# A decoder layer on eight cores: the order of remainders, spectra and block matrices

### What is the reference?

```python
xp = x @ Wp + bp
h = scan(sigmoid(log_neg_lambdas), xp * B_param)          # along the sequence
out = (h @ C) @ Wo + bo
x = layernorm(x + layernorm(out + x) * gamma + beta)

Q, K, V = x @ wq, ctx @ wk, ctx @ wv                      # 16 heads of 32
corr = irfft(rfft(Q) * conj(rfft(K)))                     # along the sequence
top_vals, top_idx = top_k(corr, 5)
w = softmax(top_vals)
out = sum(w[i] * roll(V, top_idx[i] % 32) for i in range(5))   # inside a head
x = layernorm(x + out @ wo)
...                                                       # experts, last norm
```

### What was edited?

The change moves calls in the lists of GpSimd, ScalarE and VectorE; none is added or removed but two waits on GpSimd. On GpSimd, the shifted input of sequence 0 and its root go ahead of the first half of the value weights, which then waits for the state remainder of sequence 1; the shifted input of sequence 1 comes after the context remainder; the output weight comes after the spectrum remainder of sequence 0, and the second encoder half after the sum of sequence 1 and its spectrum remainder. On ScalarE, the key spectra of sequence 1 go ahead of the output weight, and the second encoder half and the spectrum of sequence 1 are rounded later and earlier. On VectorE, the scan of sequence 1 comes after `gathered(0)` and `centred(0)`, the context remainders after the products of sequence 0, and `lags(0)` and `blocks(0)` after the products of sequence 1.

```diff
--- before.py
+++ after.py
@@ -457,29 +457,31 @@
 
                 weight("wk0")
                 weight("wk1")
-                weight("wv0")
                 pool.wait_ge(s["attn_ln_in"], 16)
                 pool.wait_ge(s["x_in0_last"], 16)
                 shifted(0)
                 root(0)
+                pool.wait_ge(s["h_lo"], 2)
+                weight("wv0")
+                root(1)
                 weight("wv1")
-                root(1)
-                shifted(1)
                 root(3)
                 pool.wait_ge(s["ctx_lo"], 2)
+                shifted(1)
                 weight("wq0")
                 weight("wq1")
                 root(4)
                 weight("idft")
                 prepared()
-                weight("wo")
                 real_part(0)
 
                 pool.wait_ge(s["sp_lo"], 2)
                 pool.wait_ge(s["x1_lo"], TT * B)
+                weight("wo")
                 weight("enc0")
+                real_part(1)
+                pool.wait_ge(s["sp_lo"], 4)
                 weight("enc1")
-                real_part(1)
                 pool.wait_ge(s["x1"], B * TT)
                 pool.wait_ge(s["pool_lo"], pool_at("enc1"))
                 pool.wait_ge(s["sp_re"], 2)
@@ -700,17 +702,17 @@
                 prepared()
                 turned_rounded()
                 first_norm(1)
+                key_spectra(1)
                 weight("wo")
-                key_spectra(1)
                 act.wait_ge(s["out_made"], B * TT)
                 weight("enc0")
-                weight("enc1")
                 spectrum(0)
                 keys_real(1)
                 query_spectra(1)
                 keys_imaginary(1)
+                weight("enc1")
+                spectrum(1)
                 top_exp(0)
-                spectrum(1)
                 mixed(0)
                 values(1, 0)
                 values(1, 1)
@@ -1445,9 +1447,9 @@
                 summarised_at = summarised(z[0], 0)
                 scan_input(1)
                 rests("fxk_hi", "fxk_lo", 0, fx, DK[0])
-                scanned(1)
                 gathered(0, summarised_at)
                 centred(0)
+                scanned(1)
                 varied(0)
                 state_rest(1)
                 residual(0)
@@ -1460,20 +1462,20 @@
                 residual(1)
                 multiplied_real(0)
                 normed_rest(1)
-                turned_rests()
                 rests("fxk_hi", "fxk_lo", 2, fx, DK[1])
                 multiplied_imaginary(0)
                 imaginary_part(0)
+                turned_rests()
                 spectrum_rest(0)
                 rests("fxq_hi", "fxq_lo", 2, fx, DQ[1])
                 search(0)
                 multiplied_real(1)
-                hot_at = lags(0)
-                blocks(0, hot_at)
                 multiplied_imaginary(1)
                 imaginary_part(1)
+                hot_at = lags(0)
+                spectrum_rest(1)
+                blocks(0, hot_at)
                 block_matrix(0)
-                spectrum_rest(1)
                 search(1)
                 hot_at = lags(1)
                 mixed_rest(0)
```

### What does the profiler show before the change?

The page is one execution under the profiler, slowest core; times in us unless marked ns, Lnnn a source line. Parts: engine busy times, 40 slices in busy tenths (PEclk is TensorE's granted clock), DMA queues, the critical chain, the costliest instruction groups (busy, mean ns, idle before and its releaser), DMA issues.

```text
span 205.6 us, 2847 instructions; the slowest of 8 cores (202.8 to 205.6 us)
## 1 busy us (share of the span) xinstructions
PE 184.3 (90%) x1037; PEld 155.3 (76%) x1037; DVE 145.3 (71%) x286; ACT 117.4 (57%) x191; POOL 83.3 (41%) x63
## 2 busy tenths in 40 slices
PE   6969998798559999989999999899999999999930
PEld 4748758696448899968899889777788877888930
DVE  2568918895992998996984762479898784427883
ACT  3876292977915202525768984765977738542420
POOL 3004498698945939601110000623786700003341
PEclk9999999999978999999999999999999999999995
DMA  6897990293200779999200000000000000000012
GB/s 140 245 322 240 348 342 18 87 299 131 102 0 0 179 173 213 255 206 300 116 0 5 0 0 0 3 0 0 0 3 3 0 0 0 0 3 0 32 71 102
DMA packets 5106, 20.24 MB, mean 98 GB/s; under 512 B 610, under 2 KB 1314, under 8 KB 3876
## 3 DMA queue, kind: packets, MB, share of 16 engines
q1 hardware_dynamic: 4848, 19.93, 33.3%
q10 hardware_dynamic: 148, 0.10, 0.2%
q0 software_dynamic: 96, 0.03, 0.1%
HBM read 18.98 MB, written 1.05 MB: 97 GB/s over the span
## 4 chain that ended last, share of the span: by engine, by line
PE 50%; DVE 23%; POOL 7%; issue 6%; DMA 6%; ACT 4%; SPq 2%; POOLq 0%; DVEq 0%; ACTq 0%
PE bank L842 27%; PE bank L1011 11%; PE bank L832 7%; DMA wk_raw<-in_L_xattn_wk_dram 6%; DVE cT L1245 3%; PE bank L974 3%; POOL wk L442 2%; DVE stat L1572 2%; ACT x L623 1%; DVE bank L1332 1%; DVE stat L1275 1%; POOL rstd L433 1%; POOL xb L420 1%; POOL wv L442 1%; DVE y L1597 1%
## 5 line engine op out<-in xcount | busy, mean ns | idle before, releaser
L442 POOL TENSOR_TENSOR dec_lo<-dec_raw,dec_hi 128x2048 fp32r<-128x2048 f32 x2 | 9.2, 4602 | 31.1 <-DVE act L1245 23.4
L433 POOL TENSOR_TENSOR rstd<-var,mhalf 128x1 f32<-128x1 f32 x8 | 6.7, 832 | 31.0 <-DVE var L1578 31.0
L1011 PE MATMUL bank<-gT,enc_hi 128*128 128x256 f32 (+1 forms) x104 | 18.7, 310 | 0.3 <-ACT gT L532 0.3
L832 PE MATMUL bank<-wk,fx 128*128 128x512 f32 x48 | 13.3, 436 | 4.4 <-DVE fx L1245 4.4
L1245 DVE TENSOR_TENSOR act<-sig,act 128x512 fp32r<-128x512 f32 (+1 forms) x11 | 7.1, 643 | 12.9 <-ACT sig L732 12.8
L1011 PEld LDWEIGHTS bank<-gT,enc_hi 128*128 128x128 f32 x104 | 15.0, 191 | 1.4 <-DVE x L1414 0.6
L832 PEld LDWEIGHTS bank<-wk,fx 128*128 128x128 f32 x48 | 10.0, 212 | 7.1 <-DVE fx L1245 4.6
L842 PE MATMUL bank<-k,e1b 128*128 128x512 f32 (+1 forms) x36 | 13.4, 379 | 0.5 <-DVE k L1502 0.5
L1539 DVE SCALAR_TENSOR_TENSOR eh<-bank,eh 128x512 fp32r<-128x512 f32 x16 | 10.7, 686 | 3.4 <-ACT eh L760 3.4
L842 PE MATMUL bank<-k,e1a 128*128 128x512 f32 (+1 forms) x36 | 12.9, 367 | 0.0
L832 PE MATMUL bank<-cT,wv 128*128 128x256 f32 x96 | 12.0, 283 | 0.7 <-POOL wv L442 0.7
(11 more groups left out here) (239 smaller groups left out, 529.2 us busy)
## 6 DMA issues: line engine op xcount, KB each, us to landing
enc_raw<-in_L_ffn_enc_w_dram SPq DMA_DIRECT2D x2, 1024.0 KB, 11.1
e1a_raw<-in_L_ffn_e_w_dram SPq DMA_DIRECT2D x2, 1024.0 KB, 11.6
dec_raw<-in_L_ffn_dec_w_dram SPq DMA_DIRECT2D x2, 1024.0 KB, 16.1
cin<-in_ctx_dram SPq DMA_DIRECT2D x2, 512.0 KB, 11.8
wk_raw<-in_L_xattn_wk_dram SPq DMA_DIRECT2D x1, 1024.0 KB, 12.4
wv_raw<-in_L_xattn_wv_dram SPq DMA_DIRECT2D x1, 1024.0 KB, 18.1
wq_raw<-in_L_xattn_wq_dram SPq DMA_DIRECT2D x1, 1024.0 KB, 19.9
wo_raw<-in_L_xattn_wo_dram SPq DMA_DIRECT2D x1, 1024.0 KB, 22.4
```

Source lines behind the costliest of these rows:

```text
L433: nc.gpsimd.tensor_tensor(rstd2[:, k, i:i + 1], var2[:, k, i:i + 1], mhalf[:, 0:1], ALU.pow).then_inc(s["rstd2"], 1)
L442: nc.gpsimd.tensor_tensor(lo, raw, hi, ALU.subtract).then_inc(s["pool_lo"], 1)
L832: mm = nc.tensor.matmul(out, stationary(i), moving(j), start=(i, j) == passes[0] and n + k == 0, stop=(i, j) == passes[-1] and n + 1 == le ...
L1011: mm = nc.tensor.matmul(enc_bank(k, tokens)[:, tokens], enc[i][:, c, here], gT[:, j, c, tokens], start=(i, j, c) == (0, 0, 0), stop=j == 1 ...
```

### What were the times without the change?

| What | Value |
|---|---|
| device time, median of three executions | 208.84 us (208.39 to 223.43) |
| profiled execution, its own time | 207.38 us |
| span of the slowest core in it | 205.6 us (cores: 202.8 to 205.6) |
| mean granted TensorE clock, die 0 and die 1 (medians) | 0.983 and 0.977 of full speed |
| busy: TensorE matmul, VectorE, ScalarE, GpSimd | 184.3, 145.3, 117.4, 83.3 us |
| chain that ended last: TensorE, VectorE, GpSimd | 50%, 23%, 7% of the span |

### What was expected?

TensorE's waits, then from the second search VectorE's path to the second block matrix, were taken to bound the kernel. Savings of 4.35 + 1.4 + 0.3, about 6 us, less 0.6, gave 5.4 us saved: 203.4 us, between 201.3 and 206.3.

### Faster or slower?

Run time went down by 1.2%.

| What | Before | After |
|---|---|---|
| device time, median of four executions (lowest to highest) | 208.62 us (207.96 to 223.43) | 205.88 us (205.33 to 206.45) |
| profiled execution, its own time | 207.38 us | 206.0 us |
| span of the slowest core in it | 205.6 us (core 2) | 204.2 us (core 0) |
| spans of the cores | 202.8 to 205.6 us | 201.5 to 204.2 us |
| mean granted TensorE clock, die 0 and die 1 | 0.983 and 0.977 | 0.973 and 0.981 |

The ratio of after to before is 0.9876, with a 95% interval of 0.9847 to 0.9906, so the change saves 1.24% or 2.6 us. The ratio leaves out the one disturbed execution of before, 223.43 us.

A forecast was written before the change was run, and what follows sets the result against it.

The forecast's parts named there:

- the forecast's sum: On TensorE, 4.35 + 1.4 + 0.3, about 6 us; less 0.6 us for VectorE's first blocks, 5.4 us saved.
- The wait for the second sequence's key spectra: TensorE ahead of the second key products: the 4.35 us wait goes, and about 1.4 us more if products run at 5.9 us.
- The start: VectorE's 3.02 us wait for the root goes, TensorE's value products wait roughly a microsecond longer: 0.3 us net saved.
- The failed step: VectorE's first blocks, between spectrum rest and second search, beside GpSimd's second encoder half: 0.6 us taken off the saving.
- The less likely case: That overlap stretches first blocks and block matrix by up to 4.5 us: 207.5 us; chance 0.23 for within 2%.
- The rival account: Raised after the measurement, no chance given: VectorE's list, with first blocks ahead of the second search, sets TensorE's block-matrix wait.

### Why was the prediction wrong?

The time, 205.88 us, fell inside the forecast's range of 201.3 to 206.3 us, near its upper end, by the range's width and not by the forecast's sum: the forecast was 5.4 us saved, faster by over 2%, and 2.6 us were saved. The main cause is one collision: GpSimd's remainder for the second half of the encoder weights, 4.58 us long, holds a tiny product on VectorE for 4.36 us, and both block matrices come 4.2 us late. With that remainder moved behind both block matrices, GpSimd's fills ahead of it and VectorE's order as it was, the kernel took 201.92 us, 0.9718 of before where the change has 0.9876: 3.3 us, give or take 1 us, which covers the 2.8 us that were missing. That kernel saves 5.9 us, close to the forecast's sum of about 6 us on TensorE, from which it took off 0.6 us for the first blocks. With the remainder behind the first block matrix only, where it holds a later difference for about 1.1 us, the kernel took 203.19 us, 0.9754 of before.

- The wait for the second sequence's key spectra: right. The forecast was that TensorE would be rid of 4.35 us of wait there and 1.4 us of slow products. TensorE no longer waits, and the products went from 7.37 to 5.63 us. The reading of its cause fits as well: with GpSimd's output weight out of the way the two context remainders took 1.28 us for 5.77 us.
- The start, where the shifted input goes ahead of the value weights so that VectorE does not wait for the root: booked at 0.3 us net. With the moves of the shifted inputs, the roots, the value weights and the scan undone the kernel took 206.64 us, 0.9930 of before, for 0.9876 with them: near 1.1 us, give or take 0.9 us. The term was probably too small, but 0.3 us is not excluded. The forecast feared that TensorE would wait a microsecond longer for the second value half; that wait is 0.44 us on core 0 and 0.43 to 0.66 us on the eight cores. Three cores now wait 0.62 to 0.73 us for the first half too, so that the two together reach 1.39 us.
- The failed step: "I take 0.6 us off for that", for the first blocks beside the second encoder half. This term should have been some 3 us (the 3.3 us above). The forecast named the overlap and even a price for it of 4.5 us, but as the less likely case, and as a stretch that might happen. It follows from the new order. GpSimd starts that remainder as soon as the spectrum remainders are written, and VectorE, two short instructions later, comes to the product: 72.53 against 72.79 us. The product then is not slowed but held to the end, 4.36 us for 0.18 us, as the two context remainders were before, the second of which ended 0.55 us after GpSimd's instruction (58.12 against 57.57 us).
- The less likely case, nearly all given back: put at 207.5 us, though 208.84 us less the sum of 6.05 us and with 4.5 us given back is 207.3 us. It had the mechanism, and the hold of 4.36 us is close to its 4.5 us; but only about 3.3 us of it reached the end, and the time was 205.88 us.
- From the wait to the end. TensorE stood 4.01 us ahead of the first mixing, and its clock fell: the mixing took 3.78 us for 1.95, the output products 6.96 us for 5.75. That looks like 3 us more, but kept busy with extra matmuls TensorE ran those products at full clock and the kernel still took 205.31 us, 0.9868 of before: TensorE only waited longer for the second block matrix. On two cores of the changed kernel it waited for that matrix even behind the slow products (0.32 and 0.26 us). The delay of VectorE sets the loss; the slow clock lies mostly beneath it.
- The rival account, that VectorE's new order is the loss, falls: in the kernel of 201.92 us the order is the same, and TensorE's waits for the two block matrices are 0.17 and 0.71 us.

The Trainium skill, "SBUF — State Buffer", section "Who interferes with whom", states that a VectorE instruction with two SBUF inputs contends with a GpSimd instruction that reads SBUF, and that whoever issues first has the shared ports for the whole instruction. The trace agrees: 4.36 us of hold, ended 0.04 us after GpSimd. By that rule the time lost is what is left of GpSimd's instruction when VectorE arrives, here 77.11 - 72.79 = 4.3 us, whatever the size of VectorE's instruction.

What stays open: the ratios of the single parts come from three groups of runs with intervals of 0.3 to 0.7% either way, so the shares of 1.1 us for the start and 3.3 us for the collision are exact to about a microsecond only; and a kernel with the middle part alone (the context remainders and the output weight moved away from the key spectra) was not run, so that what that part is worth is not measured by itself.

### What carries over to other kernels?

When work on VectorE and GpSimd is reordered, set the two new lists side by side and ask which of VectorE's instructions with two SBUF inputs can start while a long GpSimd instruction that reads SBUF runs. Here such an instruction cost what was left of GpSimd's, however small it was itself (4.36 us and 1.29 us for products and differences of 128x20 elements). A fill, which only writes, did not hold the same product (0.18 us). A long GpSimd remainder does no harm beside VectorE work that reads PSUM, such as the searches here (0.42 us with and without). A hold shows as busy time, so compare the durations of like instructions, not only the lists of waits.

### What did the runs show of the hardware?

- An instruction with one SBUF input can be held as well. A 128x2 sum with a constant took 1.79 us for 0.17 us beside a GpSimd remainder and ended 0.02 us after it, and a cast of 128x32 took 0.50 us for 0.18 us beside GpSimd's fills, which read nothing. A product of 128x20 elements with two SBUF inputs was not held by a fill of 3.51 us that ran across it: it took its usual 0.18 us. Beside the remainder that held the sum the statistics of 128x512 took 0.69 us, and beside the one that held the product for 4.36 us the reciprocal took 0.18 us, as elsewhere. The section "Who interferes with whom" of the Trainium skill's "SBUF — State Buffer" says that casts and sums with a scalar can enter modes that use two ports, and can then contend with GpSimd; these durations agree.
- After an idle time of 4.0 us TensorE's granted clock averaged 0.70 of 2.4 GHz over the next 10 us, so it stood at 1.2 GHz for a part of them; with extra matmuls in the gap it was 1.00.
